# VectorE's order inside a step of the edge MLP of a four-layer graph network

**Trace summary.** How to read it: one execution, slowest core, us unless ns; L and a number is a source line. 1 busy time by engine, 2 the same in 40 slices (tenths; PEclk the granted TensorE clock), 3 DMA queues, 4 the chain that set the end, 5 groups by cost and what they waited for, 6 DMA issues and landing times. The chain is left out here.

```text
span 6999.5 us, 81949 instructions
## 1 busy us (share of the span) xinstructions
PE 3375.2 (48%) x17051; PEld 2847.5 (41%) x17052; DVE 3259.5 (47%) x11466; ACT 1487.7 (21%) x5626; POOL 3978.7 (57%) x4054
## 2 busy tenths in 40 slices
PE   3333333365555554556776777933333352333333
PEld 2233233255554444445565556722232242332322
DVE  5666666565565555543333333433333352333335
ACT  2233333254343443331111111400000000000001
POOL 3666666625555555535555555066666646666663
PEclk7555555576667777775555555755555565555556
DMA  4111111223333333311111111011111111111111
GB/s 106 43 43 42 43 42 47 41 72 97 97 96 94 94 97 95 87 33 39 41 41 38 41 38 41 21 48 45 46 45 44 45 49 45 46 44 46 45 44 45
DMA packets 222211, 385.35 MB, mean 55 GB/s; under 512 B 85452, under 2 KB 121882, under 8 KB 221998
## 3 DMA queue, kind: packets, MB, share of 16 engines
q0 software_dynamic: 142944, 296.35, 17.2%
q1 hardware_dynamic: 79054, 86.72, 4.2%
HBM read 356.23 MB, written 26.56 MB: 55 GB/s over the span
## 5 line engine op out<-in xcount | busy, mean ns | idle before, releaser
L2249 POOL DMA_INDIRECT arena<-table_gcn,idx_now x1568 | 1524.6, 972 | 1026.3 <-ACT ew_now L2264 548.5
L2299 PE MATMUL pair<-arena,hotf 128*128 x3328 | 783.7, 397 | 1067.6 <-issue 551.7
L664 POOL DMA_INDIRECT arena<-table_key_value,idx_now x832 | 810.8, 975 | 633.1 <-ACT idx_now L652 382.8
L2299 PEld LDWEIGHTS pair<-arena,hotf 128*128 128x128 f32 x3328 | 657.0, 282 | 1206.6 <-issue 1205.3
L664 POOL DMA_INDIRECT arena<-table_attention,idx_now x832 | 845.4, 1016 | 485.0 <-issue 247.6
L2316 DVE TENSOR_SCALAR hotf<-iota,rel_now,ew_now 128x128 f32<-128x128 f32 x1664 | 435.8, 349 | 1461.9 <-remote 1347.2
L1855 POOL DMA_INDIRECT arena<-table_edge_mlp,idx_now x784 | 755.1, 963 | 569.1 <-ACT rel_now L1881 349.9
L1071 PE MATMUL pair<-wide,hotf 128*128 128x130 f32 x1664 | 425.4, 436 | 894.2 <-ACT wide L1035 710.9
L1071 PEld LDWEIGHTS pair<-wide,hotf 128*128 128x128 f32 x1664 | 365.8, 323 | 956.6 <-ACT wide L1035 757.0
L1407 PE MATMUL pair<-wide,hotf 128*128 128x132 f32 x1664 | 372.7, 393 | 634.3 <-DVE acc L1437 331.8
L1407 PEld LDWEIGHTS pair<-wide,hotf 128*128 128x128 f32 x1664 | 321.8, 285 | 678.7 <-issue 677.5
(11 more groups left out here) (371 smaller groups left out, 6223.7 us busy)
## 6 DMA issues: line engine op xcount, KB each, us to landing
key<-rel_dram SPq DMA_DIRECT2D x104, 256.0 KB
arena<-rel_dram SPq DMA_DIRECT2D x52, 512.0 KB
arena<-table_gcn,idx_now POOLq DMA_INDIRECT x1568
arena<-table_attention,idx_now POOLq DMA_INDIRECT x832
arena<-table_key_value,idx_now POOLq DMA_INDIRECT x832
arena<-table_edge_mlp,idx_now POOLq DMA_INDIRECT x784
table_attention<-arena SPq DMA_DIRECT2D x13, 512.0 KB, 3.0
table_gcn<-acc SPq DMA_DIRECT2D x26, 256.0 KB, 2.3
```

Of the source, the lines that this page charges most:

```text
L664: q_.indirect_dma_start(ring[:, slot, 0:width], None, table, bass.IndirectOffsetOnAxis(ap=idx_now[:, slot:slot + 1].bitcast(U32), axis=0)) ...
L2249: q_.indirect_dma_start(conv_ring[:, slot * D:(slot + 1) * D], None, table, bass.IndirectOffsetOnAxis(ap=idx_now[:, slot:slot + 1].bitcast ...
L2299: t_.matmul(window[:, bass.ds(offset * D, D)], hot8[:, g % 2, u, :], conv_ring[:, bass.ds(slot * D, D)], start=False, stop=False)
```

**Timings so far.**

| what | before |
|---|---|
| time, median of 3 runs | 6995.22 us (6979.57 to 7000.3) |
| the profiled execution: its own time, span | 7001.31 us, 6999.5 us |
| mean granted TensorE clock | 0.593 |
| busy over the span: PE, VectorE, ScalarE, GpSimd | 48%, 47%, 21%, 57% |
| stretch 3070 to 4480 us, which holds this loop: PE, VectorE, ScalarE, GpSimd busy | 1003.55, 460.29, 204.82, 753.67 of 1410 us |
| in it, 3900 to 4400 us: PE, VectorE busy; granted clock | 370.75, 168.44 of 500 us; 0.51 |
| in it, 4400 to 4480 us, where no gather is left: PE, VectorE busy; granted clock | 78.84, 35.04 of 80 us; 0.61 |

**Task.**

```python
def _L2_gnn_ref(h, edge_index, We1, be1, We2, be2, Wn1, bn1, Wn2, bn2):   # D = 128, EH = 64
    row, col = (edge_index[0], edge_index[1])
    e = jnp.concatenate([h[row], h[col]], axis=1)
    e = jax.nn.silu(e @ We1 + be1)
    e = jax.nn.silu(e @ We2 + be2)
    agg = jax.ops.segment_sum(e, row, num_segments=h.shape[0])
    a = jnp.concatenate([h, agg], axis=1)
    out = jax.nn.silu(a @ Wn1 + bn1) @ Wn2 + bn2
    return h + out
...
x = _layernorm(x + _L2_gnn_ref(x, edge_index, ...), axis=-1)
```

**Change tried.** VectorE's list of a step is put in another order. Nothing is added or removed, and no wait is changed.

```diff
                 def step(i, g, k):
+                    if not isinstance(k, int) or k + 2 < CSTEP_GROUPS:
+                        before_silu(i + (g + 2) // CRING, (g + 2) % CRING, k + 2)
                     if not isinstance(k, int) or k + 3 < CSTEP_GROUPS:
                         hot_look(i, g + 3, k + 3)
-                    if not isinstance(k, int) or k + 2 < CSTEP_GROUPS:
-                        before_silu(i + (g + 2) // CRING, (g + 2) % CRING, k + 2)
-                    hot_sum(k, g)
                     if not isinstance(k, int) or k > 0:
                         add(k - 1, g - 1 + CRING)
+                    hot_sum(k, g)
```

**Forecast.** The prediction took TensorE's own list to bound the loop, with VectorE off that path. Moving hot_sum, 1.65 us, removed no work and cost 0 us in each of 104 steps, giving 7000 us, range 6955 to 7055 us.

**Effect.** The edit hardly moved the run time (+0.31%).

| | before | after |
|---|---|---|
| time, median of 39 runs each | 6991.58 us (6945.86 to 7018.67) | 7010.66 us (6986.55 to 7032.56) |
| ratio, 95% interval | | 1.0031 (1.0022 to 1.0041) |
| profiled execution, span | 6999.5 us | 6988.9 us |
| from the loop's first gather to its last addition | 1395.2 us | 1404.3 us |
| of it up to the last gather, and behind it | 1301.4, 93.8 us | 1301.5, 102.8 us |

The new order is slower by 0.31%, about 22 us (the two medians differ by 19 us). The measured time lies within the predicted range of 6955 to 7055 us, but the likeliest case, a change of at most 0.3%, is just missed. One profiled execution can't show 22 us of 7000 by its span (here it went the other way); the loop alone can be compared, though it too varies by several us from one execution to the next.

The account below looks back on a forecast made before the run.

Parts of the forecast that it names:

- the likeliest case: Whole program: time within 0.3% of before, chance 0.44, against 0.25 for faster and 0.31 for slower by over 0.3%.
- The bound: In the loop TensorE's own list sets the end; it waits 175.1 us for "issue" before look-ups, and VectorE is off that path.
- The room of the sums' one-hots: Step without gathers: hot_sum ends 1.5 us before TensorE's sum needs it; additions end 0.8 us before ScalarE's silu.
- The step that failed: VectorE's list in the loop: turned one-hots come later, but TensorE wants them only after its sum, so the list has room.
- the 0 us for each step: Loop: the reordering's summed effect on each of the 104 steps is 0 us, as VectorE's list has the room.
- The strongest way to the other side: While gathers run, one-hots made last come late; half of 104 steps lose 1.3 us, some 68 us, giving 7063 us.

**Why the prediction was right, and where it failed.**

- **The bound.** That TensorE's own list sets the end, and not VectorE, held: VectorE was busy for 168.44 of 500 us while gathers ran and for 35.04 of 80 us behind them, and the change moved 0.31% only. No change was forecast as the likeliest, at 7000 us; it came out as 7010.66 us, ratio 1.0031 (1.0022 to 1.0041).
- **The room of the sums' one-hots.** In a step without gathers they were forecast to be ready 1.5 us before TensorE's sum, and the additions 0.8 us before ScalarE's silu. Measured are 1.7 and 1.3 us, and such a step lasts 8.49 us in both orders.
- **The step that failed** is the sentence that the turned one-hots "come still later, but are wanted by TensorE only after its sum", and with it the 0 us for each step. They are wanted earlier. TensorE's sum of a step takes 3.67 us at the lower level of its clock and 2.00 us at the higher one, and 24 look-ups follow it. With the one-hots ready over 3.2 us ahead, behind a sum of 3.67 us, the look-ups take 1.49 us; with one-hots that come within 1.5 us of the look-ups they take 2.8 to 3.2 us there and 2.3 to 3.3 us behind a sum of 2.00 us, and no view of waits shows it, since TensorE is busy throughout. This is the main cause found: the new order pushes the turned one-hots from 6.5 us ahead of their use to 3.7 to 3.9 us, and that is no longer enough where VectorE stands still at the loop's jump (2.9 us and more, every 12th step) or where TensorE's clock is high and the step short. With all gathers in place the same look-ups keep TensorE busy for 239.7 us before and 275.7 us after (267.5 us in a second execution): 40 rows of 24 look-ups had their one-hots under 1.5 us ahead, before there was none. With 86 of the 98 groups of gathers left out, the kernel takes 6564.13 us in the old order and 6602.53 us in the new one, 38 us more. There, with the turned one-hots behind the additions alone or with the sums' one-hots last alone, the turned one-hots are ready later as well and the loop takes 9 us more; with both moves it takes 26 us more.
- **What of the 26 us is shown.** 24.9 us of them lie in the 88 steps from the 13th on, with nearly no gathers. There the look-ups themselves take 8.3 us longer. TensorE's other matmuls, the same in number, take 17.3 us longer, and its idle time shrinks by 0.7 us; this goes with less time at the higher clock, 75.1 instead of 100.7 us (0.55 instead of 0.57 granted). Why the chip grants it less in the new order, no run isolates.
- **The strongest way to the other side** was that one-hots made last come too late while gathers run, 1.3 us in half of the steps, for 7063 us. The event is real: 11 new waits for the sums' one-hots and 23 for the turned ones, 43 us in all beside the 8.1 us at the loop's start that both kernels have. But such waits are nearly free there: with the turned one-hots made only after the addition, TensorE waited 258.2 us for them, and the time rose by 0.46%, all of it behind the last gather (136.3 instead of 93.8 us); up to there the loop got no longer, 1286.4 against 1301.4 us, since "issue" in front of the look-ups fell from 175.1 to 39.4 us. So the size was off by the absorption, not the mechanism.
- **What was luck.** The time stayed near 7000 us not because the list had the room, but because most of the cost fell into time in which TensorE would have been idle anyway. In the loop with all gathers TensorE was busy for 38.9 us more and idle for 29.8 us less, in the second execution 30.9 us more and 19.2 us less. The prediction had not counted on that: without gathers the same change cost 38 us.
- **Open.** In the kernel with all its gathers the profiled loop is longer by 9 us, in a second execution of the same kernel by 12 us. Split at the last gather, the 9 us lie behind it (102.8 against 93.8 us), but in the new order 13 sums were still to begin there instead of 12; from the start of the 92nd of the 104 sums to the end the loop takes 98.4 us before, 96.7 and 103.2 us after, so most of the cost lies ahead of that. Each of the two moves alone left the loop within 5 us of before (1395.4 and 1390.9 against 1395.2 us), although the turned one-hots behind the additions alone made the look-ups 25 us longer; how much of the longer look-ups turns into time under gathers is therefore not settled. About half of the measured 22 us is seen in no single execution, and whole executions of one kernel differ by 20 us and more anyway.

Two pages bear on this. The Trainium skill, "Advanced Engine Details and Errata", section "Engine Queue Depths", gives TensorE a queue of 64 instructions and VectorE one of 8; the 24 look-ups and their 24 weight loads would fit into 64. The 1.49 us against 3.12 us agree with it, though no run here varies the depth. The Trainium skill, "Runtime: NRT & Kernel Launch", section "Instruction fetch mechanics", says that a taken branch whose target isn't in the instruction memory stalls until it is fetched by DMA; the 2.4 us and more that VectorE stands still at each jump agree, though no run here takes a jump away.

**What to carry to other kernels.**

An operand of a long row of small matmuls has to be ready a few us before the row starts (here 3.2 us were enough behind 3.67 us of other matmuls), not when it starts: the price of being late is slower issue, which counts as busy time. So measure how far ahead an operand is ready, not only who waits, and allow for the producer's pause at a loop's jump. And where idle time has another cause (here the gathers in flight), a new wait may cost nothing at all; to see what an order is worth, take that cause out once.

**What the runs showed of the hardware.**

- While gathers are in flight, the engines get their instructions late: in the kernel after VectorE started an addition 15.1 us after the sum that it needed had ended, while TensorE crawled, and TensorE, VectorE and ScalarE took up their work again within 0.4 us of each other (3817.44, 3817.58 and 3817.76 us). The program with 86 of 98 groups of gathers left out, the loads of row numbers kept, took 0.9366 of the time, and the mean step fell from 13.4 us to 8.2 us. In that stretch of the kernel after TensorE issued one or two matmuls at a time, with up to 1.9 us of idle time in front:

```profile
3805.40 0.27 PE L1925 MATMUL pair<-arena,hotT 128*128 x2 [1.88 <-issue]
...
3807.53 0.21 PE L1925 MATMUL pair<-arena,hotT 128*128 x1 [1.86 <-issue]
```

- 24 matmuls of 128x64 in bf16 with 24 weight loads took 1.49 us behind a sum of 3.67 us with the operand ready over 3.2 us ahead, 2.5 to 2.8 us behind a sum of 2.00 us, 2.8 to 3.2 us where the operand came under 1.5 us ahead (2.3 to 3.3 us at the higher clock), and 3.3 to 3.4 us, 0.14 us each, where TensorE had just stood still.
- VectorE stood still for 2.4 to 2.9 us at the jump of a loop of 12 steps, in two of six jumps of the new order for 3.8 us and more.
- Two chips gave 6889.34 and 7008.6 us for the same kernel before, 1.7% apart, over five times the effect studied here.
